# Two attention layers on TensorE: four heads stacked in two 64-row groups, with the row maxima's matmuls placed around each pair of score matmuls

## The diff under test

The four heads of a group are put in two row groups of the array: two heads use partitions 0 to 63, two use 64 to 127. The nine products of parts are split in six large ones (48 rows) and three small ones (24 rows, and three rows for the maximum). A score is now two matmuls of 48 rows that add up in PSUM, and two heads, one of each row group, form a pair. A maximum's matmul uses the six large products alone, so the maximum that is subtracted lacks the three small ones; the softmax divides that out. The row maxima of a group come in 36 full banks of 512 columns instead of 38 of differing width, and the order puts at most one such bank ahead of a pair of scores and one behind it, each in the row group that the neighbouring matmul does not use. The causal mask of the four diagonal blocks of a bank is added by two matmuls ahead of the blocks, of 512 and 256 columns, instead of one of 128 columns for each block. The cut of the maxima into three parts moves from VectorE to GpSimd, and the turned maxima and turned outputs go through the score banks and ScalarE. A product with the values is one piece, and for most units it stands between the two pairs. The projection stores nine rows of parts for queries as well as for keys, in ten transfers for each chunk of 512 tokens instead of six.

```diff
-MROW = 96
 VW = 32
+LARGE = [(0, 2), (1, 1), (2, 0), (0, 1), (1, 0), (0, 0)]
+SMALL = [(1, 2), (2, 1), (2, 2)]
+LROWS = len(LARGE) * HD
+SROWS = len(SMALL) * HD
+MROW = SROWS
...
     steps = []
...
-        if keys > CH:
-            rest = keys - CH
-            per = {P: 4, 2 * P: 2}.get(rest, 1)
-            for h in range(0, HG, per):
-                steps.append((i, h, per, CH, rest, 1))
+    for half in range(2):
+        if half:
+            steps += [("past", half, i, s) for i in range(4) for s in range(SLOTS)]
+        steps.append(("across", half, None, None))
+        steps += [("below", half, None, s) for s in range(SLOTS)]
+        steps += [("diagonal", half, None, s) for s in range(SLOTS)]
     return steps
 STEPS = max_steps()
-NSTEP = len(STEPS)
...
+        first = 0.0 if w in (0, LAST[0] + 1) else product * (pieces(w)[0][1] / unit_cols(w)[1])
+        time += [time[-1] + scores + first, time[-1] + 2 * scores + product]
+    order, given = [], 0
+    for u in range(NU):
+        w = (u - LAG) % NU
+        made = [("product", w, i) for i in range(len(pieces(w)))]
+        items = []
+        for pair in range(SLOTS):
+            goal = min(BANKS, round(BANKS * time[2 * u + pair + 1] / (0.95 * time[-1])))
+            n = min(ROWG, goal - given)
+            items.append(("scores", pair, tuple(range(given, given + n))))
+            given += n
+            if pair == 0 and w not in (0, LAST[0] + 1):
+                items.append(made.pop(0))
+        items += made
...
-K_STORES = [(0, 0, 3, 0), (1, 1, 2, 0), (1, 0, 1, 2), (2, 2, 1, 0), (2, 0, 2, 1)]
-STORES = (1, len(K_STORES))
...
-def load_group(nc, sp, k, loaded, q_dram, k_dram, g, par, half):
-    qT, kT = k["qT"][par], k["kT"][par]
-    n = PARTS * HD
-    for x in range(PARTS):
-        for dst, dram, first in ((qT[x * n:(x + 1) * n, half, :, :], q_dram, 0),
-                                 (kT[x * n:(x + 1) * n, :, half * CH:(half + 1) * CH], k_dram, x * NT * D * PARTS)):
-            sp.dma_start(dst, bass.AP(dram.tensor, first + g * (HG * n * S) + half * CH,
-                                      [[S, n], [n * S, HG], [1, CH]])).then_inc(loaded[half][par], 16)
...
+SLOT_OF = (lambda part: part, lambda part: PARTS - 1 - part)
+PLACES = [[places(products, side, SLOT_OF[side]) for products in (LARGE, SMALL)] for side in range(2)]
+STORES = [sum(len(runs) for runs in PLACES[side]) for side in range(2)]
+NL = 8 * 16
+def load_group(nc, sp, k, loaded, g, par, half):
+    for large, q, kk, n in ((True, "qL", "kL", LROWS), (False, "qS", "kS", SROWS)):
+        for r in range(ROWG):
+            rows = slice(64 * r, 64 * r + n)
+            cols = slice(half * CH, (half + 1) * CH)
+            for dst, dram in ((k[q][par][rows, half, :, :], k[q + "_dram"]), (k[kk][par][rows, :, cols], k[kk + "_dram"])):
+                sp.dma_start(dst, bass.AP(dram.tensor, (g * HG + r) * n * S + half * CH,
+                                          [[S, n], [ROWG * n * S, SLOTS], [1, CH]])).then_inc(loaded[half][par], 16)
...
-                sp.dma_start(q_dram[seq, :, :, cols], parts[2 * c % 4][:]).then_inc(stored[0][c % 2], 16)
-                sp.wait_ge(third_done, 2 * c + 2)
-                for x, part, n, place in K_STORES:
-                    sp.dma_start(k_dram[x, seq, :, place:place + n, cols],
-                                 parts[(2 * c + 1) % 4][:, part:part + n, :]).then_inc(stored[1][c % 2], 16)
+                for s, names in enumerate((("qL", "qS"), ("kL", "kS"))):
+                    sp.wait_ge(third_done, 2 * c + s + 1)
+                    for name, runs in zip(names, PLACES[s]):
+                        for row, slot, n in runs:
+                            sp.dma_start(k[name + "_dram"][seq, :, row:row + n, cols],
+                                         parts[(2 * c + s) % 4][:, slot:slot + n, :]).then_inc(stored[s][c % 2], 16)
             for s in range(2):
...
+            def cut_max(n, half):
+                parts = cut[half]
+                pool.wait_ge(joined, n + 1)
+                nc.gpsimd.tensor_tensor(parts[:, :, 0, :], mx[half][:], zero[:], ALU.add).then_inc(chain, 1)
+                pool.wait_ge(chain, 3 * n + 1)
+                nc.gpsimd.tensor_tensor(rest[:], mx[half][:], parts[:, :, 0, :], ALU.subtract).then_inc(chain, 1)
+                pool.wait_ge(chain, 3 * n + 2)
+                nc.gpsimd.tensor_tensor(parts[:, :, 1, :], rest[:], zero[:], ALU.add).then_inc(chain, 1)
+                pool.wait_ge(chain, 3 * n + 3)
+                nc.gpsimd.tensor_tensor(parts[:, :, 2, :], rest[:], parts[:, :, 1, :], ALU.subtract).then_inc(cut_done, 1)
...
+            def copy_max(n, half, at, bank):
+                act.wait_ge(st_ready, at + 1)
+                if not (isinstance(n, int) and n < 2):
+                    act.wait_ge(m_loaded, NM * (n - 1))
+                nc.scalar.activation(mrow[half][:], st[bank][0:MPARTS, 0, 0:P], ACT.Copy).then_inc(st_free, 1)
...
-            def scores_max(g, par, s, n, bank):
-                i, h0, per, k0, keys, _ = STEPS[s]
-                ring_wait(n, bank)
-                for h in range(h0, h0 + per):
-                    out = ring[bank][:, (h - h0) * keys:(h - h0 + 1) * keys]
-                    last = nc.tensor.matmul(out, qT[par][0:MROW, i // 4, h, i % 4 * P:(i % 4 + 1) * P],
-                                            kT[par][0:MROW, h, k0:k0 + keys], start=True, stop=True)
-                    if k0 + keys == P * (i + 1):
-                        last = nc.tensor.matmul(out[:, keys - P:keys], k["ident_bf"][:], k["mask"][:],
+            def max_bank(par, n, at, bank):
+                what, half, i, s = STEPS[n // ROWG]
+                r = n % ROWG
+                if not (isinstance(at, int) and at < RING):
+                    pe.wait_ge(ring_free, at - RING + 1)
+                rows, all64 = slice(64 * r, 64 * r + LROWS), slice(64 * r, 64 * r + 64)
+                q, kk, out = qL[par], kL[par], ring[bank]
+                first = half * CH
+                if what == "past":
+                    last = nc.tensor.matmul(out[:], q[rows, half, s, i * P:(i + 1) * P], kk[rows, s, 0:CH],
+                                            start=True, stop=True)
+                elif what == "across":
+                    for t in range(SLOTS):
+                        last = nc.tensor.matmul(out[:, 256 * t:256 * (t + 1)], q[rows, half, t, 2 * P:3 * P],
+                                                kk[rows, t, first:first + 2 * P], start=True, stop=True)
+                elif what == "below":
+                    nc.tensor.matmul(out[:, 0:P], q[rows, half, s, P:2 * P], kk[rows, s, first:first + P],
+                                     start=True, stop=True)
+                    last = nc.tensor.matmul(out[:, P:CH], q[rows, half, s, 3 * P:4 * P],
+                                            kk[rows, s, first:first + 3 * P], start=True, stop=True)
+                else:
+                    tiles = out[:].rearrange("p (t k) -> p t k", t=4)
+                    mask = k["mask"][all64, :].unsqueeze(1)
+                    nc.tensor.matmul(tiles, k["pick"][all64, 0, :], mask.broadcast_to([64, 4, P]),
+                                     start=True, stop=False, skip_group_check=True)
+                    nc.tensor.matmul(tiles[:, :, 64:P], k["pick"][all64, 1, :], mask[:, :, 0:64].broadcast_to([64, 4, 64]),
+                                     start=False, stop=False, skip_group_check=True)
+                    for b, t in enumerate(POSITIONS):
+                        last = nc.tensor.matmul(tiles[:, b, :], q[rows, half, s, t * P:(t + 1) * P],
+                                                kk[rows, s, first + t * P:first + (t + 1) * P],
                                                 start=False, stop=True, skip_group_check=True)
                 last.then_inc(ring_ready, 1)
...
+            def turn_max(n, half, at, bank):
+                st_wait(at)
+                pe.wait_ge(cut_done, n + 1)
+                nc.tensor.matmul(st[bank][0:MPARTS, 0, 0:P], cut[half][:].rearrange("p r a x -> p (r a x)"),
+                                 k["ident_bf"][:], start=True, stop=True).then_inc(st_ready, 1)
...
-            def scores(g, par, u, pair, first):
+                    last = nc.tensor.transpose(st[bank][:, 0, i * P:(i + 1) * P], oT[:, i * P:(i + 1) * P], k["ident"][:])
+                last.then_inc(st_ready, 1)
+            def scores(par, u, s, at, bank, before, after, lead):
...
-                if not (first and u == 0):
-                    pe.wait_ge(exp_done, 2 * NU * g + 2 * u + pair - 1)
-                for h in range(2):
-                    hh = 2 * pair + h
-                    mm = nc.tensor.matmul(st[pair][:, h, 0:n], kT[par][0:MROW + PARTS, hh, j * P:(j + 1) * P],
-                                          qT[par][0:MROW + PARTS, c, hh, q0 - c * CH:q0 - c * CH + n], start=True, stop=True)
-                mm.then_inc(st_ready, 1)
...
```

(215 more changed lines are left out.)

282 lines of the change are left out of this document (133 added, 149 removed).

## What the kernel has to compute

```python
x = x + attn_a(layernorm(x))      # 4 sequences of 1024 tokens, 128 wide, 16 heads of 8
x = x + moe(layernorm(x))         # 8 experts, top 2
x = x + attn_b(layernorm(x))
x = x + moe(layernorm(x))

# each attention, per sequence and head:
scores = einsum('bhqd,bhkd->bhqk', q, k) / sqrt(8)
scores = where(causal, scores, -inf)
ctx    = einsum('bhqk,bhkd->bhqd', softmax(scores), v)
```

## Where the time went without the edit

| what | value |
| --- | --- |
| time, median of 3 runs (lowest to highest) | 1809.85 us (1809.34 to 1811.36) |
| span of the profiled execution | 1812.0 us |
| TensorE matmul busy | 1525.7 us (84%) |
| TensorE weight load busy | 849.7 us (47%) |
| VectorE busy | 1205.3 us (67%) |
| ScalarE busy | 861.0 us (48%) |
| GpSimd busy | 600.7 us (33%) |

### One profiled run, no edit

One profiled execution on the slowest core, in us unless ns is written; L12 is line 12 of the kernel. 1 busy time (PEld: TensorE's weight loads), 2 busy tenths in 40 slices (PEclk: granted clock), 3 DMA queues, 4 the chain that ended last, 5 costly groups with the idle time before them and its releaser, 6 DMA issues. The chain is left out here.

```text
span 1812.0 us, 37813 instructions
## 1 busy us (share of the span) xinstructions
PE 1525.7 (84%) x10732; PEld 849.7 (47%) x10733; DVE 1205.3 (67%) x3099; ACT 861.0 (48%) x1350; POOL 600.7 (33%) x793
## 2 busy tenths in 40 slices
PE   4599999999998659887377999999999976688871
PEld 2334444444443538777333344444444436487771
DVE  7688888888883862222296888888888838522223
ACT  2336666666666213332252566666666652233323
POOL 5302121111111127777442112121212123377774
PEclk9689999999999759999765899999999986599996
DMA  4831111111110101111365112111111101011115
GB/s 124 251 125 41 40 40 40 40 40 40 40 40 1 36 16 46 46 46 45 83 189 177 28 33 49 34 46 35 45 37 43 27 1 47 12 47 45 46 44 154
DMA packets 119052, 105.02 MB, mean 58 GB/s; under 512 B 18704, under 2 KB 114128, under 8 KB 118736
## 3 DMA queue, kind: packets, MB, share of 16 engines
q1 hardware_dynamic: 108944, 85.08, 17.2%
q0 software_dynamic: 9216, 18.89, 3.8%
q10 hardware_dynamic: 832, 0.33, 0.1%
HBM read 62.56 MB, written 40.89 MB: 57 GB/s over the span
## 5 line engine op out<-in xcount | busy, mean ns | idle before, releaser
L760 DVE TENSOR_REDUCE aa_mx<-aa_ring 128x1 f32<-128x512 f32 (+3 forms) x608 | 369.4, 654 | 65.7 <-PE aa_ring L660 40.5
L760 DVE TENSOR_REDUCE ab_mx<-ab_ring 128x1 f32<-128x512 f32 (+3 forms) x608 | 369.2, 653 | 63.2 <-PE ab_ring L660 39.0
L634 ACT ACTIVATE aa_prob<-aa_st 128x1024 f32<-128x1024 f32 (+3 forms) x384 | 290.6, 809 | 177.8 <-PE aa_st L688 177.3
L634 ACT ACTIVATE ab_prob<-ab_st 128x1024 f32<-128x1024 f32 (+3 forms) x384 | 290.5, 809 | 168.2 <-PE ab_st L688 167.7
L657 PE MATMUL aa_ring<-kT,qT 96*128 96x512 bf16 (+3 forms) x768 | 229.8, 340 | 13.3 <-PEq L321 8.7
L657 PE MATMUL ab_ring<-kT,qT 96*128 96x512 bf16 (+3 forms) x768 | 229.9, 340 | 12.4 <-PEq L321 7.7
L610 POOL TENSOR_SCALAR_AFFINE_SELECT aa_prob<-aa_prob 128x512 f32<-128x512 f32 x128 | 81.3, 635 | 409.7 <-ACT aa_prob L634 409.6
L610 POOL TENSOR_SCALAR_AFFINE_SELECT ab_prob<-ab_prob 128x512 f32<-128x512 f32 x128 | 81.3, 635 | 408.1 <-ACT ab_prob L634 408.0
L688 PE MATMUL aa_st<-qT,kT 99*128 99x512 bf16 (+3 forms) x768 | 179.5, 326 | 3.0 <-ACT aa_prob L634 1.9
L688 PE MATMUL ab_st<-qT,kT 99*128 99x512 bf16 (+3 forms) x768 | 179.7, 327 | 2.0 <-ACT ab_prob L634 1.9
L706 PE MATMUL aa_pv<-aa_prob,v 128*32 128x512 f32 (+3 forms) x1536 | 163.5, 498 | 1.2 <-POOL aa_prob L610 1.0
(11 more groups left out here) (295 smaller groups left out, 2404.5 us busy)
## 6 DMA issues: line engine op xcount, KB each, us to landing
qT<-q_parts SPq DMA_DIRECT2D x192, 96.0 KB
kT<-k_parts SPq DMA_DIRECT2D x192, 96.0 KB
k_parts<-pa_parts SPq DMA_DIRECT2D x16, 256.0 KB, 3.1
w<-in_w SPq DMA_DIRECT2D x2, 2048.0 KB, 11.8
xn_rows<-xn SPq DMA_DIRECT2D x8, 512.0 KB, 3.4
pb_y<-expert_rows SPq DMA_DIRECT2D x16, 256.0 KB, 3.5
k_parts<-pb_parts SPq DMA_DIRECT2D x16, 256.0 KB, 3.1
close_y<-expert_rows SPq DMA_DIRECT2D x16, 256.0 KB, 5.1
```

The costliest lines, as they stand in the source:

```text
L634: nc.scalar.activation(prob[u % PBUF][:, 2 * pair:2 * pair + 2, 0:n], st[pair][:, :, 0:n], ACT.Exp, scale=SCALE).then_inc(exp_done, 1)
L760: nc.vector.tensor_reduce(dst, ring[bank][:, 0:per * keys].rearrange("p (h k) -> p h k", k=keys), AX.X, ALU.max).then_inc(ring_free, 1)
```

## On the chip

| | before | after |
| --- | --- | --- |
| time, median | 1810.61 us (1809.34 to 1812.79) | 1879.8 us (1873.03 to 1881.59) |
| span of the profiled execution | 1812.0 us | 1879.9 us |

The account below looks back on a forecast made before the run. TensorE was taken as the limit: 7.7 + 7.5 + 11.5 = 26.7 us a group, 27.1 with waits for VectorE. Over 30 groups that gains 45 us, less 12 to 15 charged: 1779 us, range 1722 to 1842.

Parts of the forecast that it names:

- The row groups run side by side: Scores in steady attention: the two row groups overlap, so a pair still costs two passes, 7.7 us a group.
- TensorE's own share: TensorE in a steady group: 28.6 us before; after, scores 7.7, maxima 7.5, value products and transposes 11.5, sum 26.7 us.
- the remainder for value products and transposes: TensorE time of a steady group left after scores, maxima's blocks and masks: 11.5 us, kept the same after the change.
- the diagonal banks run nearly alone: Maxima: 8 diagonal banks of 1,280 columns have only their outermost matmul beside a score; all maxima add 7.5 us.
- the step that failed: Steady group: VectorE needs 23.3 us plus about 1.5; dense stretches wait for it, so 26.7 becomes 27.1 us.
- The stores: Projections: 18 rows in ten transfers instead of 12 in six; 12 to 15 us charged, including the first group's load.

## Review

### Why the prediction was wrong

**The main cause.** The change slows the kernel from 1810.6 to 1879.8 us for two reasons. In a steady group of four heads it makes TensorE's work only 1.0 us shorter and adds 2.3 us of waits to TensorE's fixed order, so 30.06 us become 31.35, 39 us in all. And the two attentions' openings, from a projection's first matmul to the second group, take 28 us more. The waits are shown by taking them away: with the turned maxima moved to a place where GpSimd's cut is long done a group took 30.28 us, with VectorE reading half of each bank 29.58 us, with both 29.0 us, below the 30.06 of before.

The forecast of 1779 us missed by 101 us. About 84 of these are the groups, which were to shrink by 1.5 us and grew by 1.3 (30 of them): 1.9 us of each from waits and 0.8 from short gaps, nearly all where TensorE's row or column groups change, which the prediction did not price. About 12 us are the first groups, where the clock rose late, and about 3 us the stores.

**The row groups run side by side: right.** The prediction reckoned that a pair of scores still costs two passes. In the trace two heads' matmuls of 512 columns start 0.01 us apart and the pair moves on in two steps of 0.23 and 0.21 us, as the pair of the kernel before did with half the matmuls. With all heads in one row group the steps were 0.43 us and the kernel took 2599 us, part of that by a lower clock (0.73 granted over the span, 0.89 in the changed kernel).

**TensorE's own share: right in its columns, and a term left out.** The prediction took 28.6 us for a group by dividing 200 us by seven copies of values, one a group, a count with a fence post too many: the copies are 30.06 us apart. The error went into the remainder for value products and transposes (11.5 us, in fact 13.0) and so into both sides alike. It then forecast 1.9 us less of TensorE. Measured: 1.8 us less of streaming columns, but 0.8 us more in gaps of 0.05 to 0.13 us, a term that the prediction put at nothing. There are 24 such gaps in a group before and 33 after, and the nine more all stand beside maxima and outputs that are now turned through the score banks. So TensorE's share fell by 1.0 us, half of what was forecast. The prediction also reckoned that the diagonal banks run nearly alone, a score standing beside their last matmul only. In the timeline the score starts beside the third of six:

```profile
311.25 0.39 PE L754 MATMUL aa_ring<-mask,pick 64*128 64x512 bf16 x1
...
311.48 0.27 PE L756 MATMUL aa_ring<-mask,pick 64*128 64x256 bf16 x1
...
311.59 0.22 PE L759 MATMUL aa_ring<-kL,qL 48*128 48x128 bf16 x1
...
311.60 0.33 PE L791 MATMUL aa_st<-qL,kL 48*128 48x384 bf16 x1
311.65 0.33 PE L759 MATMUL aa_ring<-kL,qL 48*128 48x128 bf16 x3
```

**The waits: the step that failed.** The prediction allowed 0.4 us more a group for waits, on VectorE alone, because the 25 us of its work fit into 27; measured were 2.3 us more. Fitting on average is not enough. TensorE runs one fixed order with a ring of three banks for the maxima and two for everything that ScalarE reads, and each place where the order reaches a bank too soon stops all that comes behind. Counted by columns, TensorE's gaps above 0.13 us grew from 0.71 to 2.98 us a group: about 1.4 us for the ring (0.55 before the change), 0.77 us for the chain of four small GpSimd operations that now cuts the maxima, and 0.80 us in unit 6 of the order, where three pairs of scores (the last of unit 5 and both of unit 6) follow each other without a value product between. The growth is thus shared almost evenly by VectorE, GpSimd and ScalarE. In unit 6 the order comes back to a score bank before its exponential has ended, as the timeline of a group in the changed kernel shows (idle before and its releaser in brackets):

```profile
328.77 0.60 PE L791 MATMUL aa_st<-qL,kL 48*128 48x512 bf16 x2
...
329.62 1.02 ACT L713 ACTIVATE aa_prob<-aa_st 128x1024 f32<-128x1024 f32 x1 [0.68 <-PE aa_st L795]
329.68 0.39 PE L740 MATMUL aa_ring<-kL,qL 48*128 48x512 bf16 x1
...
330.70 0.39 PE L791 MATMUL aa_st<-qL,kL 48*128 48x512 bf16 x2 [0.63 <-ACT aa_prob L713]
```

The maximum is out at 329.68, the next pair only at 330.70, 0.8 us after the maximum's columns end: the exponential ends at 330.64. ScalarE itself had stood idle for 0.68 us until the scores came, so it is not ScalarE's total work that holds the order. Another 0.77 us goes at the end of unit 0, where the matmul that turns (transposes) the maxima stands right behind VectorE's join of them and the GpSimd chain that it needs:

```profile
347.35 0.22 POOL L643 TENSOR_TENSOR aa_cut<-aa_mx,aa_zero 128x16 bf16<-128x16 f32 x1
...
348.24 0.22 POOL L649 TENSOR_TENSOR aa_cut<-aa_rest,aa_cut 128x16 bf16<-128x16 f32 x1
...
348.51 0.24 PE L772 MATMUL aa_st<-ident_bf,aa_cut 128*48 128x128 bf16 x1 [0.60 <-POOL aa_cut L649]
```

TensorE became faster, the engines that read its banks did not: a bank's maximum takes 0.68 us on VectorE and a pair's exponential 1.02 us on ScalarE, before and after, while a pair of scores with two maxima, 0.85 us of columns before (four times 0.213), now takes 0.75 us to the start of the value product behind it.

**The stores: right in kind, a little small.** The prediction charged 12 to 15 us for the projections' added stores and the first load. The first maxima of the two attentions start 10.9 and 5.2 us later, 16 us in all. Without the small products' stores the first attention opened at 84.6 us, against 85.3 before. The second opened 2.9 us sooner, hardly more than the 2.5 us by which that stretch varied between kernels with all stores, so for it the cause stays open.

**The clock in the first group: not foreseen.** Before, the granted clock rose from 0.50 to 1.00 at 110 us, 2 us after the first scores. Afterwards the scores began at 119 us on TensorE, and the granted clock stayed at 0.50 until 145 us, with TensorE busy nearly throughout:

```profile
120.00:145.00 25.00, 24.61 (x140) 8.51 (x136) 14.04 (x22) 12.17 (x17) 4.46 (x13) 0.50 0.30 126
```

From the first maximum to the second group, the first attention took 9.4 us more and the second 2.9 us; in the second the clock rose 2 us after the first scores before and 9 us after them afterwards. An earlier opening did not mend it (38.74 against 38.77 us for the first group without the small stores). In the kernel with the turned maxima moved the clock rose at 130 us, and the first group took 31.7 us. What holds the clock there was not settled.

### What to carry to other kernels

When one engine with a fixed order is made faster, price each place where it hands a buffer over, not the other engines' totals: VectorE was busy for 79 of 100 us, and TensorE still waited for it 1.4 us in each group, the most of any engine. A small chain on another engine (four GpSimd operations, 1.1 us) belongs well ahead of the matmul that needs it; moving the two matmuls that turn a group's maxima gave back 1.1 us of each group, 0.77 us of it this wait. And count a period from one event to the same event of the next round, not as a window divided by a count.

### What the runs showed of the hardware

With all scores and maxima in one row group, TensorE was busy for 99.07 of 100 us and was granted 0.61 of full clock on average over these 100 us, in stretches at 0.50 and at 1.00, while the same instructions spread over both row groups kept 1.00 at 94.03 us busy of 100, and the kernel before kept 1.00 at 99.10 us. So busy time alone did not decide the clock here. And a matmul of one row group started ahead of three matmuls of the other that stand before it in the order: the score at 311.60 us, the last three of the diagonal bank's six from 311.65 us on.
